# A state-space layer loop: response and bias rows written into PSUM by ScalarE, the layer norm's rstd chain for two steps at a time

### What is the reference?

```python
for i in range(NL):                                  # NL = 4, Bz = 8, Hh = 128, 512 tokens
    z = layernorm_channels(h, ln_w[i], ln_b[i])
    K = ...                                          # kernel of 512 taps from log_dt, A, C
    y = irfft(rfft(z, 2L) * rfft(K, 2L))[..., :L] + z * D_skip[:, None]
    y = gelu(y)
    out = einsum('oh,bhl->bol', W, y) + bvec[None, :, None]      # 2H outputs
    h = out[:, :Hh] * sigmoid(out[:, Hh:]) + h
g = silu(ffn_fp8(xn)); x = x + h * g                 # then attention and experts (unchanged)
```

### What was edited?

The response row (layer norm bias through the convolution) stays in one float32 tile and ScalarE copies it into the y bank before the inverse matmuls of its step, which now accumulate on it; it copies the GLU bias, broadcast to all partitions, into `glbank` ahead of the GLU matmuls. The two identity matmuls, the two bias matmuls and the split of the response are gone; the split of the bias into bf16 parts keeps only the 128 columns of the fp8 gate. Four matmuls ahead of the loop open the banks once. The rstd chain runs once for two steps (8 columns in place of 4), in even steps, with statistics four steps ahead in place of three. The last add of the convolution on VectorE moves behind the GLU product of step k-2 and the statistics. `rstd_chain` has the eleven operations of the old `rstd`, unchanged.

```diff
+            def rstd(stat, done, n, u):
+                pool.wait_ge(stat, C * (n + 1))
+                rstd_chain(done, RSTD * n, stats[:, u, :, 1], stats[:, u, :, 4], stats[:, u, :, 2], stats[:, u, :, 5],
+                           [rs[:, u, m, :] for m in range(8)], [pconst[:, m, 0, :] for m in range(7)])
+            def layer_rstd(p, slot, side):
+                pool.wait_ge(lstats, 2 * C * (p + 1))
+                s = lstat[:, slot:slot + 2, :, :]
+                rstd_chain(lrstd, RSTD * p, s[:, :, :, 1], s[:, :, :, 4], s[:, :, :, 2], s[:, :, :, 5],
+                           [lrs[:, side, m, :, :] for m in range(8)], [pconst[:, m, :, :] for m in range(7)])
...
-        resp_high = sb("resp_high", [P, NL, T], F32R)
-        resp_low = sb("resp_low", [P, NL, T], F32R)
-        ident_r = sb("ident_r", [P, P], F32R)
+        resp = sb("resp", [P, NL, T])
         w_glu = sb("w_glu", [P, NL, 2 * H])
-        biases = sb("biases", [3, NL * 2 * H + H], BF16)
-        b_glu = biases[:, 0:NL * 2 * H].rearrange("p (l o) -> p l o", l=NL)
-        b_ffn = biases[:, NL * 2 * H:]
+        b_rows = sb("b_rows", [P, NL, 2 * H])
...
                     pool.wait_ge(far_step, 2 * k + 1)
                     one = tmps[1][:, :, H:3 * H]
                     pool.tensor_tensor(one, one, tmps[2], ALU.add).then_inc(far_step, 1)
-                if ahead(k, 2):
-                    pool.wait_ge(zn_ready, C * (k + 1))
-                    rstd(lstats, lrstd, k + 2, u)
-                elif k + 2 - NL * B < 2:
-
-                    pool.wait_ge(zn_ready, C * (k + 1))
+                if u == 0 and ahead(k, 2):
+                    if at_least(k, 2):
+                        pool.wait_ge(zn_ready, C * k)
+                    layer_rstd(pair_of(k, 2), k_slot(k, 2), pair_of(par["q"], 2) % 2)
+                elif not ahead(k, 2) and k + 2 - NL * B < 2:
+
+                    pool.wait_ge(zn_ready, C * NL * B)
                     rstd(nstats, nrstd, k + 2 - NL * B, u)
                 if behind(k, 2):
                     n = k - 2
...
-            for n in range(2):
-                rstd(lstats, lrstd, n, n)
+            layer_rstd(0, 0, 0)
             run_steps(pool, step)
             first_residual(2)
             def scaled(n, u):
...
-            def make_zn(n, u):
-                act.wait_ge(lrstd, RSTD * (n + 1))
+                normalize(h[:, ds(n), :, :].squeeze(1), x_in[:, ds(n), :, :].squeeze(1), rs[:, u, 0, :], rs[:, u, 1, :],
+                          (x_norm, h_ready))
+
+            def make_zn(n, u, pair, side):
+                act.wait_ge(lrstd, RSTD * (pair + 1))
                 if not isinstance(n, int) or n >= 2:
                     act.wait_ge(z_ready, n - 1)
                 hb = h[:, ds(n % B), :, :].squeeze(1) if not isinstance(n, int) else h[:, n % B, :, :]
-                normalize(zn[:, u, :, :], hb, u, (zn_ready, zn_ready))
+                normalize(zn[:, u, :, :], hb, lrs[:, side, 0, u, :], lrs[:, side, 1, u, :], (zn_ready, zn_ready))
...
+            def seed_y(n, u):
+                nc.scalar.copy(ybank[u][:, :], of(n, resp)).then_inc(y_seeded, 1)
+            def seed_glu(n):
+                rows = b_rows[:, n // B:n // B + 1, :] if isinstance(n, int) else b_rows[:, ds(n // B), :]
+                nc.scalar.copy(glbank[:, :, :].rearrange("p a (c o) -> p (a c) o", c=2),
+                               rows.broadcast_to([P, C, 2 * H])).then_inc(glu_seeded, 1)
+            act.wait_ge(armed, 1)
+            act.wait_ge(small_w, 4)
+            act.wait_ge(resp_ready, NL)
+            seed_y(0, 0)
+            seed_y(1, 1)
             def step(k):
                 u = k_par(k)
+                if behind(k, 2):
+                    if at_least(k, 3):
+                        act.wait_ge(glu_ready, k - 2)
+                    seed_glu(k - 2)
                 if ahead(k, 1):
-                    make_zn(k + 1, 1 - u)
+                    make_zn(k + 1, 1 - u, pair_of(k, 1), pair_of(par["q"], 1) % 2)
                 elif k + 1 - NL * B < 2:
                     norm1(k + 1 - NL * B, 1 - u)
                 if behind(k, 1):
...
                     if not (isinstance(n, int) and n < 2):
                         act.wait_ge(glu_psum, n - 1)
                     act.activation(y[:, 1 - u, :], ybank[1 - u][:, :], ACT.Gelu_apprx_tanh).then_inc(y_ready, 1)
+                    if behind(k, -1):
+                        act.wait_ge(y_ready, n + 1)
+                        seed_y(k + 1, 1 - u)
                 if behind(k, 2):
                     n = k - 2
                     act.wait_ge(glu_psum, n + 1)
...
-            pe.wait_ge(ident_ready, 1)
-            pe.wait_ge(resp_split, NL)
+            pe.wait_ge(resp_ready, NL)
+            pe.wait_ge(q8T_ready, B)
+            for bank in (ybank[0][:, :], ybank[1][:, :], glbank[:, 0, :], glbank[:, 1, :]):
+                mm = pe.matmul(bank, ones3[:, :], b_ffn[:, :].unsqueeze(1).broadcast_to([3, C, H]), start=True, stop=True)
+            mm.then_inc(armed, 1)
             def step(k):
                 u = k_par(k)
...
-                    if behind(n, 2):
-                        pe.wait_ge(y_ready, n - 1)
-                    pe.matmul(ybank[1 - u][:, :], ident_r[:, :], of(n, resp_high), start=True, stop=False)
-                    pe.matmul(ybank[1 - u][:, :], ident_r[:, :], of(n, resp_low), start=False, stop=False)
+                    pe.wait_ge(y_seeded, n + 1)
                     for c in range(C):
                         for m in range(NK):
                             mm = pe.matmul(ybank[1 - u][:, c * P:(c + 1) * P], acc[:, 1 - u, m, c * H:(c + 1) * H],
-                                           inv[:, m, :], start=False, stop=(c == C - 1 and m == NK - 1))
+                                           inv[:, m, :], start=False, stop=(c == C - 1 and m == NK - 1),
+                                           skip_group_check=True)
                     mm.then_inc(y_psum, 1)
                 if behind(k, 2):
...
-                    if not (isinstance(n, int) and n < 1):
-                        pe.wait_ge(glu_ready, n)
-                    dyn = not isinstance(n, int)
-                    wg = w_glu[:, ds(n // B), :].squeeze(1) if dyn else w_glu[:, n // B, :]
-                    bg = b_glu[:, ds(n // B), :].broadcast_to([3, 2, 2 * H]) if dyn \
-                        else b_glu[:, n // B:n // B + 1, :].broadcast_to([3, 2, 2 * H])
+                    pe.wait_ge(glu_seeded, n + 1)
+                    wg = w_glu[:, n // B, :] if isinstance(n, int) else w_glu[:, ds(n // B), :].squeeze(1)
                     for a in range(2):
-                        pe.matmul(glbank[:, a, :], ones3[:, :], bg, start=True, stop=False)
                         for c in range(2):
                             mm = pe.matmul(glbank[:, a, c * 2 * H:(c + 1) * 2 * H],
                                            y[:, u, (2 * a + c) * P:(2 * a + c + 1) * P], wg,
-                                           start=False, stop=(c == 1))
+                                           start=False, stop=(c == 1), skip_group_check=True)
                     mm.then_inc(glu_psum, 1)
                 if isinstance(k, int) and k == NL * B + 1:
                     kvr(0)
...
-            def layer_stats(n, u):
-                if not isinstance(n, int) or n >= 2:
-                    dve.wait_ge(lrstd, RSTD * (n - 1))
+            def layer_stats(n, slot, pair):
+                if at_least(n, 4):
+                    dve.wait_ge(lrstd, RSTD * (pair - 1))
                 dve.wait_ge(h_ready, n + 1)
                 hb = h[:, ds(n % B), :, :].squeeze(1) if not isinstance(n, int) else h[:, n % B, :, :]
-                norm_stats(hb, u, lstats)
-            def split_response(l):
-                dve.wait_ge(resp_ready, l + 1)
-                dve.scalar_tensor_tensor(out=resp_low[:, l, :], in0=ybank[1][:, :], scalar=cols[:, l:l + 1],
-                                         in1=resp_high[:, l, :].bitcast(F32), op0=ALU.mult,
-                                         op1=ALU.subtract).then_inc(resp_split, 1)
+                for c in range(C):
+                    dve.bn_stats(lstat[:, slot, c, :], hb[:, c, :]).then_inc(lstats, 1)
...
-            layer_stats(2, 0)
+            layer_stats(2, 2, 1)
+            layer_stats(3, 3, 1)
             def step(k):
                 u = k_par(k)
...
-                    dve.wait_ge(conv_step, w + C)
-                    dve.wait_ge(far_step, 2 * (k + 1))
-                    a = acc[:, u, :, H:]
-                    dve.tensor_tensor(a, a, tmps[1], ALU.add).then_inc(conv_step, 1)
                 if behind(k, 2):
                     n = k - 2
...
-                if ahead(k, 3):
-                    layer_stats(k + 3, 1 - u)
-                elif k + 3 - NL * B < 2:
+                if ahead(k, 4):
+                    layer_stats(k + 4, k_slot(k, 4), pair_of(k, 4))
+                if ahead(k, 0):
```

(106 more changed lines are left out.)

### What does the profiler show before the change?

One profiled execution on the slowest core, in us unless ns is written; L12 is line 12 of the kernel. 1 busy time (PEld: TensorE's weight loads), 2 busy tenths in 40 slices (PEclk: granted clock), 3 DMA queues, 4 the chain that ended last, 5 costly groups with the idle time before them and its releaser, 6 DMA issues.

```text
span 746.4 us, 11158 instructions
## 1 busy us (share of the span) xinstructions
PE 545.1 (73%) x2841; PEld 367.0 (49%) x2842; DVE 586.1 (79%) x1070; ACT 243.9 (33%) x535; POOL 525.2 (70%) x819
## 2 busy tenths in 40 slices
PE   0024455987699999999999987866666664898920
PEld 0024454554367666676667764643433443465510
DVE  7999999786788888888788866488888896665645
ACT  1244443565223333233232322322222222222221
POOL 4456657655599999999999999587777751354545
PEclk9998879995799999999999999977887898999975
DMA  7000000200400000000000000000000001222252
GB/s 275 1 0 1 2 1 16 101 1 0 170 1 0 0 0 0 0 0 0 0 0 0 0 1 0 1 15 14 15 15 14 15 22 46 58 73 64 60 146 100
DMA packets 16987, 22.95 MB, mean 31 GB/s; under 512 B 2741, under 2 KB 13621, under 8 KB 16441
## 3 DMA queue, kind: packets, MB, share of 16 engines
q1 hardware_dynamic: 14072, 17.55, 7.2%
q0 software_dynamic: 2304, 4.74, 2.0%
q10 hardware_dynamic: 576, 0.26, 0.1%
HBM read 15.12 MB, written 7.43 MB: 30 GB/s over the span
## 4 chain that ended last, share of the span: by engine, by line
DVE 28%; POOL 24%; PE 20%; issue 17%; ACT 4%; DMA 2%; SPq 1%; POOLq 1%; DVEq 1%; ACTq 0%
PE glbank L1132 4%; POOL rs L568 4%; DVE arena L1146 3%; POOL x_sorted L652 3%; POOL rs L579 3%; DVE arena L1245 3%; DVE arena L1448 3%; PE zbank L996 2%; POOL arena L609 2%; POOL arena L613 2%; PE zbank L1116 2%; ACT arena L748 2%; DVE spectra L1153 2%; PE xbank L942 2%; DVE arena L1648 1%
## 5 line engine op out<-in xcount | busy, mean ns | idle before, releaser
L1448 DVE TENSOR_TENSOR arena<-zbank,spectra 128x384 f32<-128x384 f32 (+3 forms) x128 | 139.2, 1149 | 15.6 <-PE zbank L996 14.4
L748 ACT ACTIVATE arena<-arena,rs 128x128 f32 (+1 forms) x160 | 66.0, 483 | 169.5 <-POOL rs L584 169.5
L996 PE MATMUL zbank<-arena,const 128*128 128x512 f32 x192 | 92.1, 618 | 5.9 <-DVE arena L1448 5.9
L1008 PEld LDWEIGHTS ybank<-const,arena 128*128 128x128 f32 x768 | 91.8, 194 | 2.8
L1008 PE MATMUL ybank<-const,arena 128*128 128x128 f32 x768 | 91.9, 277 | 0.0
L673 POOL DMA_INDIRECT y_routed<-arena,ids x40 | 38.3, 959 | 50.9 <-ACT arena L878 50.0
L1026 PE MATMUL glbank<-w_glu,arena 128*128 (+1 forms) x256 | 72.4, 405 | 0.0
L1455 DVE TENSOR_TENSOR arena<-arena 128x1152 f32<-128x1152 f32 x32 | 43.5, 1360 | 35.7 <-POOL arena L613 35.7
L899 PE MATMUL zbank<-arena 128*32 128x64 f32 x128 | 19.1, 254 | 64.7 <-POOL arena L553 51.9
L613 POOL TENSOR_TENSOR arena<-arena 128x768 f32<-128x768 f32 x32 | 57.9, 1809 | 3.5 <-DVE arena L1448 0.9
L996 PEld LDWEIGHTS zbank<-arena,const 128*128 128x128 f32 x192 | 37.9, 199 | 41.3 <-issue 39.8
(11 more groups left out here) (223 smaller groups left out, 1338.8 us busy)
## 6 DMA issues: line engine op xcount, KB each, us to landing
routed<-in_w_routed SPq DMA_DIRECT2D x1, 3072.0 KB, 10.3
arena<-x_sorted SPq DMA_DIRECT2D x40, 64.5 KB, 1.9
routed<-in_x SPq DMA_DIRECT2D x1, 2048.0 KB, 10.4
arena<-in_x SPq DMA_DIRECT2D x1, 2048.0 KB, 8.0
arena<-y_routed SPq DMA_DIRECT2D x8, 256.0 KB, 5.0
out<-arena SPq DMA_DIRECT2D x8, 256.0 KB, 2.1
const<-in_const SPq DMA_DIRECT2D x1, 1088.0 KB, 5.0
y_routed<-arena,ids POOLq DMA_INDIRECT x40
```

Source lines behind the costliest of these rows:

```text
L748: act.activation(out[:, c, :], src[:, c, :], ACT.Identity, scale=rs[:, u, 0, c:c + 1], bias=rs[:, u, 1, c:c + 1]).then_inc(done[c == C - 1 ...
L996: mm = pe.matmul(zbank[:, m, :], fwd[m], zn[:, u, :, :], start=True, stop=True)
L1008: mm = pe.matmul(ybank[1 - u][:, c * P:(c + 1) * P], acc[:, 1 - u, m, c * H:(c + 1) * H], inv[:, m, :], start=False, stop=(c == C - 1 and ...
L1448: dve.tensor_tensor(dst.rearrange("p k (c h) -> p k c h", c=n), zbank[:, :, 0:n * H].rearrange("p k (c h) -> p k c h", c=n), sp_d.unsqueez ...
```

### How fast was the old version?

| what | us |
| --- | --- |
| median of three executions (746.78 to 748.60) | 748.51 |
| span of the profiled execution | 746.4 |
| its busy time: TensorE / VectorE / GpSimd / ScalarE | 545.1 / 586.1 / 525.2 / 243.9 |
| busy in 300 to 400 us (layer loop): TensorE / VectorE / GpSimd / ScalarE | 100.0 / 83.5 / 93.6 / 32.8 |
| granted clock of TensorE in 300 to 400 us, as a share of full | 1.00 |
| one step of the layer loop (start of the inverse matmuls, 308.16 to 316.63) | 8.47 |

### What was predicted before the run?

The prediction took a closed loop of waits through each layer-loop step as the bound, 8.7 or 8.8 us against 8.47. Its sum was 748.5 + 9 (loop) - 4 (ahead of it) = 753.5 us; forecast 753, range 738 to 764.

### Did it help?

The kernel needs nearly the same time, 0.41% more.

| kernel | median us (lowest to highest, runs) | ratio to before, 95% interval |
| --- | --- | --- |
| before | 748.45 (746.58 to 749.33, 12) | |
| changed | 750.94 (749.47 to 752.79, 12) | 1.0041 [1.0029, 1.0053] |

The account below looks back on a forecast made before the run.

Parts of the forecast that it names:

- TensorE and GpSimd stop being the limits: Layer loop: about 1.5 to 1.9 us of TensorE and about 2 us of GpSimd go per step, so neither limits.
- The order closes a ring of about 8.7 us: Layer loop: tanh, product, statistics, add, inverse and GLU matmuls wait in a closed loop, 8.35 us, about 8.7 with handoffs.
- The handoffs: Layer loop: six handoffs of 0.04 to 0.2 us, with the first weight load, bring 8.35 us to about 8.7.
- The members as listed: Layer loop: tanh 0.60, product 0.60, statistics 0.78, add 1.36, inverse matmuls 2.8, GLU matmuls 2.2, given as 8.35 us.
- The residual and the add delay each other, 0.1 us a step: Layer loop: GpSimd's residual add falls beside VectorE's add and the two delay each other; 0.1 us allowed.
- 8 to 10 over the loop: Layer loop: a step goes from 8.47 to 8.7 or 8.8 us, 8 to 10 us more over the loop.
- 4 us gained ahead of the loop: Ahead of the loop: bias split on 128 instead of 1152 columns, four response splits of 0.74 us gone; 4 us less.
- The way to the other side, 7.6 us a step where only the bank's alternation is left: Layer loop: early tanh leaves only the convolution bank's alternation, 7.6 us per step, kernel near 718 us; chance of faster 0.32.

### Why the prediction came out right, and which of its terms were wrong

The main cause of the outcome: the change frees TensorE and GpSimd, but by moving VectorE's last convolution add behind the GLU product and the statistics it makes a ring of one step (tanh, product, statistics, add, inverse matmuls, GLU matmuls), and in every second step GpSimd's residual add runs into that ring and stretches VectorE's add from 1.34 to 2.03 us. A step takes 8.2 to 8.3 us without the overlap and 8.9 with it, 8.6 on average, against 8.47 before. With one wait that keeps the two apart and nothing else, the kernel took 740.9 us, 0.9% under the kernel before; with the overlap it takes 750.9, 0.4% above it. A second cause adds to it: the rstd chain for two steps makes the entry into the loop about 4.2 us late. With the first two steps' chains apart and the loop as it is, the kernel took 746.6 us, a ratio of 0.9985 [0.9972, 0.9999] to the kernel before. So either repair alone takes the loss away, and no run has both.

- *TensorE and GpSimd stop being the limits.* Right. Their busy share of a stretch of 100 us in the loop fell from 100.0 and 93.6 to 86.0 and 67.9 us, and TensorE now idles 0.9 to 1.5 us ahead of each step's inverse matmuls.
- *The order closes a ring of about 8.7 us.* Right as a mechanism: with the add put ahead of the statistics, 0.78 us less in the ring, the shorter steps fell from 8.25 to 7.71 us and the kernel took 739.5 us. The size was off: the ring itself is 8.25 us. The GLU matmuls were taken with 2.2 us, read from a kernel where two bias matmuls stood among them; alone they take 1.89 us. The handoffs, taken with about 0.35 us, come to 0.2 to 0.3 us in all. (The members as listed add up to 8.34, not 8.35.)
- *The residual and the add delay each other, 0.1 us a step.* An overlap that costs time was right, its size too small: the add is 0.69 us longer in every second step, 0.34 on average. Nor do the two delay each other: the residual, which began first, kept its 1.27 us. In the kernel before, from which the prediction read it, it was no different: there the add began first and kept its 1.36 us, and only GpSimd's subtraction was long. Ring too long by 0.45 us, delay too short by 0.24: the mean step came out at 8.6 where 8.7 to 8.8 was forecast, +2.4 us over the 27 steps from the first to the 28th inverse group in the traces, not 8 to 10 over the loop.
- *4 us gained ahead of the loop.* Wrong, in its sign: the loop begins 4.4 us later (188.90, before 184.47). The smaller bias split did save 4.2 us of VectorE (the first quantisation of the fp8 gate starts at 128.7, before 132.9), but ScalarE's copies of the spectra hold the next batch, and the second starts only 1.5 us earlier. What was missed: the paired chain needs the statistics of two steps before the first can be normalised, ScalarE holds the last gate batch behind that, and TensorE spends 1.8 us on opening the banks. With the first pair as two chains the kernel took 746.6 us, so the pairing at the entry alone costs about 4.2 us.
- *Nothing was said of the end of the loop.* From the 28th to the 32nd inverse group it is 4.1 us faster: there GpSimd also computes the gate's residuals, was busy for 36.8 of 39.3 us before, and has fewer chains to run now (31.0 of 35.2 us). This is read from the two traces; no run isolates it.
- *The way to the other side, 7.6 us a step where only the bank's alternation is left.* It didn't happen, and undoing the order isn't enough for it: with the add directly behind the multiplications the kernel took 744.2 us, 8.2 to 8.3 us a step, because VectorE then waits up to 2.0 us for GpSimd's sum, which stands behind the rstd block.

So 750.9 us, against a forecast of 753, is in good part luck. In the traces the loop from the first to the 32nd inverse group is 1.7 us shorter than before, where 8 to 10 us more were forecast, and the entry 4.4 us later, where 4 us less were forecast; the two errors, of some 11 and 8 us, lie on opposite sides. In the traces the loss lies in the entry, which the prediction had as a gain; the ring is why the loop gave back so little of the work that is gone.

### What carries over to other kernels?

When a change takes work off the busiest engines, look for the closed rings of waits that the new order makes, from one iteration to the next, and add up the members of each: moving one operation behind a result of the same iteration can turn slack of a whole step into none. What sits on such a ring must be kept from running beside an operation of another engine that slows it; a wait that costs the other engine nothing was worth 1.3% here. And batching a small chain for two iterations delays the first of them: do the first pair singly.

### What did the runs show of the hardware?

VectorE's add with both inputs in SBUF and GpSimd's residual add don't share the time of an overlap: the one that began first keeps its length and the other does its work after it. With the residual first by 0.45 us the add took 2.03 us and the residual 1.27; with the add first by 0.33 us the add took 1.35 and the residual 2.17; apart they took 1.34 and 1.28. A short operation fares the same: a subtraction of the rstd chain that began 0.07 us after the add in the kernel before took 1.34 us, and 0.20 where no such add ran beside it. The Trainium skill says this in "SBUF — State Buffer", section "Who interferes with whom": a VectorE instruction with two SBUF inputs contends with a GpSimd instruction that reads SBUF, and the order of issue decides who blocks. The traces agree for these operations.

One GpSimd operation did not behave so: the power of the rstd chain on 8 columns, 1.65 us long (302.82 to 304.47 in the changed kernel), covers nearly all of VectorE's add (303.17, 1.34 us), and neither is longer than elsewhere. The same section of the Trainium skill calls the port pair that the two engines share an exclusive lock. In this row neither waited for the other, so if the lock holds here, it isn't held for all of the power; no run here tells why. That power took 1.02 us for 4 columns and 1.65 for 8, while the chain's other operations take 0.20 us for either where VectorE's add doesn't hold them up, so doubling the width halves the cost of all of the chain but one.
